# First graph layer of a four-layer graph network: dense sums on two engines, shorter lags, roots for two units at once

### Which function is being tuned?

```python
def _L1_gnn_ref(x, edge_index, W, b):
    src, dst = edge_index
    agg = segment_sum(x[src], dst, num_segments=x.shape[0])
    return relu(agg @ W.T + b)

def _L2_gnn_ref(h, edge_index, ln_gamma, ln_beta, W, b):
    hn = layernorm(h, ln_gamma, ln_beta)
    ...
    cat = concatenate([hn, message], axis=1)
    return cat @ W.T + b

x = layernorm(x + _L1_gnn_ref(x, edge_index, W1, b1))
x = layernorm(x + _L2_gnn_ref(x, edge_index, ln_g, ln_b, W2, b2))
```

### What was edited?

Six things are altered. Of the dense sums, those of odd units move to VectorE. The dense chain's lags fall from 5 to 12 down to 1 to 10, so it begins one place behind the first gathers. Roots and their inverses are taken for two units in one instruction, at every other place. The two-column copy of VectorE becomes a multiplication by ones. The SyncE queue issues a place's load ahead of its stores. ScalarE normalizes a unit one place later than the place in which its pair is inverted, or for the even unit of a pair in the same place.

```diff
+def same_parity(g):
+    return g // 2 + 1
...
-        s_u, s_mv, s_root, s_inv, s_c = sem("u"), ...
+        s_u = (sem("u_even"), sem("u_odd"))
...
                 def load(i, b):
-                    sp.wait_ge(s_u, upto(i, b, RG))
+                    g = RG * i + b
+                    if g >= RG:
+                        sp.wait_ge(s_u[g % 2], same_parity(g - RG))
...
-                turns(sp, U, RG, [(store_acc, 0), (store_bc, 3), (load, 0), (store_c, AL + 3), (store_x3, AL + 7),
-                                  (store_x3T, AL + 8)],
-                      tail=[(U + 7, lambda: store_bc(XI, XK))])
+                turns(sp, U, RG, [(load, 0), (store_acc, 2), (store_bc, 5), (store_c, 4), (store_x3, 9),
+                                  (store_x3T, 10)],
+                      tail=[(U + 9, lambda: store_bc(XI, XK))])
...
-                    if g >= AL:
-                        first(g - AL)
+                    if g and (g - 1) % 2 == 0:
+                        first(g - 1)
...
-                turns(pe, U, RG, [(b_turn, 0), (product, AL + 4), (b_product, 1), (turn, AL + 3), (turn3, AL + 7)],
+                turns(pe, U, RG, [(b_turn, 0), (product, 5), (b_product, 1), (turn, 4), (turn3, 9)],
...
-                    v.tensor_copy(bc[:, k, 0:n, D], got[:, k, 1, 0:n, D])
+                    v.tensor_tensor(bc[:, k, 0:n, D], got[:, k, 1, 0:n, D], K["ones"][:, 0:n], ALU.mult)
...
+                def first(i, b):
+                    g = RG * i + b
+                    if g % 2:
+                        v.wait_ge(s_ald[b], 16 * (i + 1))
+                        v.wait_ge(s_c, upto(i, b, RG))
+                        v.tensor_tensor(u[:, b], x[:, b, :, 0:D], rows_of(K["rb1"][:, :]), ALU.add).then_inc(s_u[1], 1)
...
                 def inverse(i, b):
-                    v.wait_ge(s_root, upto(i, b))
-                    step(v.reciprocal(inv[:, b, :], root[:, b, :]))
-                    v.tensor_tensor(irs[:, b, :], root[:, b, PER:], inv[:, b, 0:PER], ALU.mult)
-                    v.scalar_tensor_tensor(shift[:, b, :], mv[:, b, :, 0], -1.0, inv[:, b, PER:], ...).then_inc(s_inv, 1)
+                    if b % 2:
+                        two = slice(b - 1, b + 1)
+                        v.wait_ge(s_root, upto(i, b))
+                        step(v.reciprocal(inv[:, two, :], root[:, two, :]))
+                        v.tensor_tensor(irs[:, two, :], root[:, two, PER:], inv[:, two, 0:PER], ALU.mult)
+                        v.scalar_tensor_tensor(shift[:, two, :], mv[:, two, :, 0], -1.0, inv[:, two, PER:], ...).then_inc(s_inv, 2)
...
-                turns(v, U, RG, [(walk, 0), (stats, AL + 1), (total, AL + 5), (b_total, 2), (inverse, AL + 2), (b_inverse, 3),
-                                 (inverse2, AL + 6)], step, 7,
+                turns(v, U, RG, [(walk, 0), (first, 1), (stats, 1), (total, 6), (b_total, 2), (inverse, 2), (b_inverse, 3),
+                                 (inverse2, 7)], step, 7,
...
-                turns(act, U, RG, [(b_take, 0), (take, AL + 3), (roots, AL + 1), (b_roots, 2), (rows, AL + 2), (roots2, AL + 5),
-                                   (rows2, AL + 6), (b_rows, 3), (take3, AL + 7)],
+                turns(act, U, RG, [(b_take, 0), (take, 4), (roots, 1), (b_roots, 2), (rows, 3), (roots2, 6),
+                                   (rows2, 8), (b_rows, 4), (take3, 9)],
```

More of the change, by code:

```diff
@@ L1211, in layer1 @@
         s_cst, s_x3st, s_x3Tst = ([sem(f"{n}{b}") for b in range(RG)] for n in ("cst", "x3st", "x3Tst"))
-        s_u, s_mv, s_root, s_inv, s_c = sem("u"), sem("mv"), sem("root"), sem("inv"), sem("c")
+        s_u = (sem("u_even"), sem("u_odd"))
+        s_mv, s_root, s_inv, s_c = sem("mv"), sem("root"), sem("inv"), sem("c")
         s_turn, s_cT, s_mm, s_y, s_mv2 = sem("turn"), sem("cT"), sem("mm"), sem("y"), sem("mv2")
@@ L1267, in first @@
                         pool.wait_ge(s_c, g - RG + 1 + RG)
-                    pool.tensor_tensor(u[:, b], x[:, b, :, 0:D], rows_of(K["rb1"][:, :]), ALU.add).then_inc(s_u, 1)
-                prime(pool, s_u)
+                    pool.tensor_tensor(u[:, b], x[:, b, :, 0:D], rows_of(K["rb1"][:, :]), ALU.add).then_inc(s_u[0], 1)
                 for g in range(U):
@@ L1284, in _ @@
                 gather(pool, got[:, XK, 1, 0, :], K["x1"], K["edge_idx"][:, T - 1, 1:2]).then_inc(s_got[XK], 16)
+                if (U - 1) % 2 == 0:
+                    first(U - 1)
                 for k in range(RG):
@@ L1287, in _ @@
                 gather(pool, lead[:, :], K["accd"][0], K["lead_idx"][:, :]).then_inc(s_lead, 16)
-                for g in range(U - AL, U):
-                    first(g)
                 pool.wait_ge(s_lead, 16)
@@ L1371, in b_total, with b_inverse @@
                     moments(v, step, s_gate, bst[:, k], bmv[:, k], bu[:, k], n).then_inc(s_bmv, 1)
[L1373 to L1377, removed]
-                                           ALU.mult).then_inc(s_binv, 1)
+                def b_inverse(i, k):
+                    if k % 2:
+                        two = slice(k - 1, k + 1)
+                        at = 2 * (RG * i + k - 1)
+                        v.wait_ge(s_broot, upto(i, k))
+                        step(v.reciprocal(binv[:, two, :], broot[:, two, :]))
+                        v.tensor_tensor(K["irs2B"][:, at:at + 4].rearrange("p (k t) -> p k t", k=2), broot[:, two, 2:4],
+                                        binv[:, two, 0:2], ALU.mult)
+                        v.scalar_tensor_tensor(bshift[:, two, :], bmv[:, two, :, 0], -1.0, binv[:, two, 2:4], ALU.mult,
+                                               ALU.mult).then_inc(s_binv, 2)
@@ new lines, in extra_inverse @@
+                def extra_inverse():
+                    at = 2 * (RG * XI + XK)
+                    v.wait_ge(s_broot, upto(XI, XK))
+                    step(v.reciprocal(binv[:, XK, :], broot[:, XK, :]))
+                    v.tensor_tensor(K["irs2B"][:, at:at + 2], broot[:, XK, 2:4], binv[:, XK, 0:2], ALU.mult)
+                    v.scalar_tensor_tensor(bshift[:, XK, :], bmv[:, XK, :, 0], -1.0, binv[:, XK, 2:4], ALU.mult,
+                                           ALU.mult).then_inc(s_binv, 1)
@@ L1380, in stats @@
+                def first(i, b):
[4 more added lines that the diff above has]
+                        v.tensor_tensor(u[:, b], x[:, b, :, 0:D], rows_of(K["rb1"][:, :]), ALU.add).then_inc(s_u[1], 1)
                 def stats(i, b):
-                    v.wait_ge(s_u, upto(i, b))
+                    v.wait_ge(s_u[b % 2], same_parity(RG * i + b))
                     moments(v, step, s_gate, st[:, b], mv[:, b], u[:, b], PER).then_inc(s_mv, 1)
@@ L1384, in inverse @@
                 def inverse(i, b):
-                    v.wait_ge(s_root, upto(i, b))
-                    step(v.reciprocal(inv[:, b, :], root[:, b, :]))
-                    v.tensor_tensor(irs[:, b, :], root[:, b, PER:], inv[:, b, 0:PER], ALU.mult)
-                    v.scalar_tensor_tensor(shift[:, b, :], mv[:, b, :, 0], -1.0, inv[:, b, PER:], ALU.mult, ALU.mult).then_inc(s_inv, 1)
+                    if b % 2:
[3 more added lines that the diff above has]
+                        v.tensor_tensor(irs[:, two, :], root[:, two, PER:], inv[:, two, 0:PER], ALU.mult)
+                        v.scalar_tensor_tensor(shift[:, two, :], mv[:, two, :, 0], -1.0, inv[:, two, PER:], ALU.mult,
+                                               ALU.mult).then_inc(s_inv, 2)
@@ L1400, in inverse2 @@
                 def inverse2(i, b):
-                    v.wait_ge(s_root2, upto(i, b))
-                    step(v.reciprocal(inv2[:, b, :], root2[:, b, :]))
-                    v.scalar_tensor_tensor(shift2[:, b, :], mv2[:, b, :, 0], -1.0, inv2[:, b, :], ALU.mult, ALU.mult).then_inc(s_inv2, 1)
+                    if b % 2:
+                        two = slice(b - 1, b + 1)
+                        v.wait_ge(s_root2, upto(i, b))
+                        step(v.reciprocal(inv2[:, two, :], root2[:, two, :]))
+                        v.scalar_tensor_tensor(shift2[:, two, :], mv2[:, two, :, 0], -1.0, inv2[:, two, :], ALU.mult,
+                                               ALU.mult).then_inc(s_inv2, 2)
                 step(v.memset(acc[:, RG - 1, 1, :], 0.0))
                 prime(v, s_walk, s_bu, s_bmv, s_binv, s_mv, s_inv, s_y, s_mv2, s_inv2)
-                turns(v, U, RG, [(walk, 0), (stats, AL + 1), (total, AL + 5), (b_total, 2), (inverse, AL + 2), (b_inverse, 3),
-                                 (inverse2, AL + 6)], step, 7,
-                      tail=[(U + 4, extra), (U + 6, lambda: b_total(XI, XK, 1)), (U + 7, lambda: b_inverse(XI, XK, 1))])
+                turns(v, U, RG, [(walk, 0), (first, 1), (stats, 1), (total, 6), (b_total, 2), (inverse, 2), (b_inverse, 3),
+                                 (inverse2, 7)], step, 7,
+                      tail=[(U + 4, extra), (U + 6, lambda: b_total(XI, XK, 1)), (U + 7, extra_inverse)])
             @block.scalar
```

(31 more changed lines are left out.)

### What did one profiled run look like?

How to read it: one execution, slowest core, us unless ns; L and a number is a source line. 1 busy time by engine, 2 the same in 40 slices (tenths; PEclk the granted TensorE clock), 3 DMA queues, 4 the chain that set the end, 5 groups by cost and what they waited for, 6 DMA issues and landing times. The chain is left out here.

```text
span 6242.5 us, 88335 instructions
## 1 busy us (share of the span) xinstructions
PE 4197.0 (67%) x20840; PEld 3078.8 (49%) x20840; DVE 3998.3 (64%) x13563; ACT 3486.6 (56%) x8858; POOL 3942.8 (63%) x4450
## 2 busy tenths in 40 slices
PE   1333339997436666799979699976488860188885
PEld 0111125554225555577768588856477750044443
DVE  4444446666758898666644577754588860387776
ACT  0111114445868888788856355546466650088887
POOL 2777767773666676355547466657266657577776
PEclk8555559998557777899989899987699985599998
DMA  5222226544966777699979699976499970144443
GB/s 212 63 63 63 63 64 129 129 132 140 290 203 206 224 221 224 225 330 335 341 267 328 214 357 357 359 236 195 143 322 335 337 240 5 25 135 131 132 131 97
DMA packets 796519, 1248.42 MB, mean 200 GB/s; under 512 B 257432, under 2 KB 401572, under 8 KB 794344
## 3 DMA queue, kind: packets, MB, share of 16 engines
q1 hardware_dynamic: 669832, 1027.99, 49.6%
q0 software_dynamic: 126176, 214.79, 13.2%
HBM read 581.00 MB, written 669.13 MB: 200 GB/s over the span
## 5 line engine op out<-in xcount | busy, mean ns | idle before, releaser
L442 POOL DMA_INDIRECT g_got<-rows,srcb x588 | 579.3, 985 | 520.4 <-DVE g_diff L2135 375.6
L442 POOL DMA_INDIRECT g_seen<-sd,srcb x588 | 567.3, 965 | 250.2 <-issue 192.9
L442 POOL DMA_INDIRECT g_got<-rows,hidx x588 | 601.6, 1023 | 179.2 <-issue 179.2
L2306 PE MATMUL g_pY<-g3w,g_dT 128*128 128x512 f32 (+1 forms) x1568 | 559.2, 512 | 2.6 <-ACT g_heads L2365 2.3
L442 POOL DMA_INDIRECT l_got<-x,edge_idx x393 | 373.3, 950 | 205.1 <-DVE l_bu L1368 99.8
L442 POOL DMA_INDIRECT e_xs<-in_x,e_slot x392 | 386.1, 985 | 119.5 <-issue 119.5
L610 PE MATMUL e_psT<-ident,e_acc 128*128 128x128 f32 x196 | 93.2, 475 | 524.1 <-DVE e_acc L563 524.1
L637 ACT ACTIVATE e_attv<-e_logit,batt 128x1 f32<-128x1 f32 x196 | 57.7, 295 | 674.7 <-DVE e_logit L550 674.7
L2306 PEld LDWEIGHTS g_pY<-g3w,g_dT 128*128 128x128 f32 x1568 | 307.2, 201 | 229.2 <-issue 211.9
L1520 PE MATMUL g_bank<-g2d,g_hx 128*128 128x264 f32 x1568 | 406.0, 388 | 0.0
L2365 ACT ACTIVATE g_heads<-g_pY,g_s 128x128 f32<-128x128 f32 x1176 | 321.0, 391 | 109.4 <-PE g_pY L2306 109.2
(11 more groups left out here) (516 smaller groups left out, 14504.0 us busy)
## 6 DMA issues: line engine op xcount, KB each, us to landing
g_pre<-home_pre SPq DMA_DIRECT2D x198, 264.0 KB
rows<-g_h SPq DMA_DIRECT2D x198, 256.0 KB
rows<-l_hh SPq DMA_DIRECT2D x98, 512.0 KB
turned<-l_hhT SPq DMA_DIRECT2D x98, 512.0 KB
g_hx<-turned SPq DMA_DIRECT2D x98, 512.0 KB
rows<-g_hh SPq DMA_DIRECT2D x98, 512.0 KB
turned<-g_hhT SPq DMA_DIRECT2D x98, 512.0 KB, 5.1
accd<-g_acc SPq DMA_DIRECT2D x196, 256.0 KB
```

Of the source, the lines that this page charges most:

```text
L442: return pool.indirect_dma_start(dst, None, table, bass.IndirectOffsetOnAxis(idx, 0))
L2306: last = pe.matmul(to, dT[:, k % 2, kb, t * P:(t + 1) * P], rhs, start=(kb == 0), stop=(kb == KB - 1))
```

### How fast was the old version?

| what | value |
| --- | --- |
| time, median of 3 runs | 6248.74 us |
| the profiled execution: its time, its span | 6244.32 us, 6242.5 us |
| first gather of the stage | at 1809.95 us |
| walks of places 0 to 4 start | 1816.43, 1821.81, 1826.66, 1831.76, 1836.53 us |
| VectorE's first dense instruction | at 1844.27 us |
| last walk of the stage starts, VectorE's last instruction of the stage starts | 2496.43 us, 2554.51 us |
| VectorE's period without walks (2521.42 to 2526.16 us) | 4.74 us |
| in the place shown below: the sum `bu` starts, its length; next gather starts | 2202.95 us, 0.42 us; 2204.13 us |
| starts of that unit's other three gathers | 2205.39, 2206.65, 2207.90 us |
| gathers from issue to landing, 1900 to 2480 us, median | 3.9 us |
| VectorE's idle time ended by a gather's landing, same stretch | 2.1 us, 4 times |
| ScalarE's idle time ended by TensorE, same stretch | 74.7 us, 77 times |

### What happened to the run time?

New time over old: 0.9962, so close to no change.

The changed kernel took 6226.16 us, the median of 7 runs (6213.93 to 6236.74); the kernel before took 6250.42 us beside it (6245.59 to 6251.91). The ratio is 0.9962, with a 95% interval of 0.9951 to 0.9973: faster by 0.38%, about 24 us.

The account below looks back on a forecast made before the run. VectorE was taken to set the pace in the stage's long middle. From 6248.7 us, 32 us for the middle and 12 us for the ends were subtracted, giving about 6205 us, with 6178 to 6232 holding it 8 times in 10.

Parts of the forecast that it names:

- The ends: Start and tail of the stage: dense work fills VectorE's idle first places, about three places of 4.74 us leave the tail; 12 us.
- The middle: Long middle of the stage, paced by VectorE: net about 0.35 us of 7.1 saved in each of some 92 places; 32 us.
- The sequence: VectorE's work per middle place: paired inversions save about 0.53 us, the new addition costs about 0.33 us on average.
- Pairing two units' inversions: VectorE's three inversions, 1.10 us a place, cost little more than half for two units at once: about 0.53 us goes.
- the addition in every other place: New 512-element VectorE addition in every other middle place: 0.60 us, so about 0.33 us a place with its gap.
- The holding: VectorE's 0.33 us copy looks held by GpSimd's addition; with every other addition left there, about 0.15 us a place goes.
- What was said to limit it: Gathers start after an edge sum and must land two places on; even places lengthen that loop, perhaps halving the 32 us.
- The allowance of half of the 32 us: Some waiting expected in the gather loop of the middle, so the gain there may be half of 32 us.
- The way to the other side: Gather loop absorbs the gain, additions held about 0.3 us a place, ScalarE and VectorE wait: about 6260 us; slower 0.06.

### Why was the prediction right in direction and half off in size?

**What the time came from.** The kernel became faster by 24 us chiefly because the dense chain starts beside the first gathers: the tail behind the last walk shrank from 71.2 to 53.2 us. With the shorter lags and the new queue order alone, everything else as before, the kernel took 6238.31 us, 14 us less than the 6252.64 us of the kernel before beside it. With the rest of the change alone it took 6243.91 us, 9 us less. That the whole came to over half of the 44 us forecast is owed to the ends; the larger term of the forecast brought less than a fifth of itself.

**The ends, forecast 12 us.** Dense work was to fill VectorE's idle first places, and about three places of 4.74 us to leave the tail. The tail behind the last walk lost 18.0 us and the start grew by 2.7: 15.3 us. The mechanism was right and the term a little small.

**The middle, forecast 32 us.** This is the term that was mis-sized: it brought 5.8 us in the profile (626.5 to 620.7 us between the walk of place 9 and the last). VectorE was said to save 0.35 us in each of 92 places: 0.20 us by a shorter sequence, and 0.15 us because its small copy would no longer be held by GpSimd's addition. (Held means that a small VectorE instruction that starts while GpSimd's addition runs does not finish before it.) Two things take time from the middle, holds and waits of VectorE's walk for a gather; the last column is what is left without them. Each row is one execution, in us:

| kernel | middle | held | walks wait for gathers | rest |
| --- | --- | --- | --- | --- |
| before | 626.5 | 16.6 | 5.1 | 604.8 |
| changed | 620.7 | 13.0 | 10.3 | 597.4 |
| changed, edge sum ahead of the dense sum | 620.2 | 12.5 | 8.7 | 599.0 |
| changed, loads one place earlier | 622.8 | 20.7 | 5.1 | 597.0 |
| changed, both | 601.6 | 0.0 | 1.8 | 599.8 |

The four kernels with the same instructions have the same rest within 3 us, so to within those 3 us holds and late gathers are the difference between them. The 5.8 us can be taken apart in the same way, 7.4 + 3.6 - 5.2:

- *The sequence: 7.4 us in place of 18.* The rest fell by 7.4 us (604.8 to 597.4) in 88 places, 0.08 us each. Pairing two units' inversions saved 0.44 us a place for 0.53 forecast; the addition in every other place costs 0.69 us for 0.60. Each is near, but of their difference, 0.20 us a place, less than half was left.
- *The holding: 3.6 us in place of 14.* Half of the additions left GpSimd, but the holds only fell from 16.6 to 13.0 us. The multiplication that replaced the copy is held more rarely and longer, 12 times by 0.7 us where the copy was 70 times by 0.2, and another small product, of 128x4 elements, which was never held in the middle before, is now held 12 times for 3.5 us in all.
- *Late gathers: 5.2 us lost.* VectorE's walks waited 10.3 us for gathers where they had waited 5.1. GpSimd's additions waited 41.4 us for the loads of their dense rows between 1900 and 2440 us, where they had waited for none, and gathers queued behind them.

Neither of the two disturbances goes away by itself. With the loads one place earlier the wait for them vanished and the holds grew: 6232.41 us. With the edge sum moved ahead alone, which frees gather buffers sooner, GpSimd's wait for loads grew to 108.3 us and its late additions held the 128x4 product for 11.5 us: 6230.44 us. With both, the holds were gone and the kernel took 6208.98 us, with a middle 25 us shorter than before. That is most of the 32 us, but not by the forecast's parts: 16.6 of the 25 us are the holds that vanished, 5.0 the shorter sequence and 3.3 the waits.

**What was said to limit it.** The prediction named the loop from edge sum over gathers and landing to the walk two places on, and allowed that half of the 32 us might go there. Waiting at that walk did come. But the wait for loads ahead of it was not seen: the step took for granted that dense rows would be there when GpSimd reached them, though the diff cuts the lead of the load. GpSimd's addition started 11.7 us behind the issue of its load in the median before, and 4.5 us now, with 4.2 us from issue to landing. The short lead alone does not make the 41.4 us: with the shorter lags and nothing else it was 4.3 us, and GpSimd waited 7.2 us for loads. What adds the rest was not singled out. The allowance of half of the 32 us was also too small: 26 us went, and late gathers were the smaller part.

**The way to the other side.** It priced VectorE's additions being held by GpSimd's. The big addition was never the one held (0.68 to 0.70 us in all 49 cases); the small instructions were. With all additions put back on GpSimd the kernel took 6236.54 us and its multiplications were held for 27.7 us, so moving half of them to the fuller engine did no harm (by the medians 10 us of gain, with intervals that overlap). It also named ScalarE and VectorE waiting for each other; between 1900 and 2440 us VectorE's waits for anything but gathers were 2 us together, none of them ended by ScalarE or TensorE.

Why single runs of one kernel differ so much was not settled. The changed kernel's seven runs spread over 23 us, those of the kernel before over 6 us beside them and, in another 23 runs, over 20 us. TensorE's granted clock is not the reason: of those 23 runs 11 had 0.88 and 12 had 0.81 of full speed, with medians of 6251.9 and 6252.9 us.

### What carries over to other kernels?

When the fullest engine's sequence is shortened, look at once at what stood just behind it: here a load, a gather buffer and an instruction of GpSimd that holds VectorE's small ones each stood in the way, and easing one only handed its time to the next. Count a gain that overlaps start and tail apart from a gain per repetition; here the first kind was collected in full, 15.3 us for 12, and the second hardly, 5.8 us for 32. A small instruction can lose more than a large one: what counts is whether it meets the other engine's long instruction. An experiment that frees one small instruction has not removed the holding until the other small ones have been looked at: here it passed from the multiplication to the 128x4 product, and the time stood still (6230.44 us for 6226.16).

### What did the runs show of the hardware that was not expected?

A VectorE multiplication of 128x2 elements with both inputs in SBUF takes 0.15 us free and up to 1.14 us against a GpSimd addition of 128x512, ending 0.02 to 0.03 us behind it in 13 of 13 cases. A product of 128x4 elements with both inputs in SBUF takes 0.16 us free and did the same in 13 cases, up to 0.82 us. A reciprocal of 128x8 elements, which has one input, started within a GpSimd addition 21 times in the middle of the stage and was never lengthened. Turning the copy into a multiplication of two inputs did not take it out of GpSimd's way. By the Trainium skill, page "SBUF — State Buffer", section "Who interferes with whom", a VectorE instruction with two SBUF inputs contends with a GpSimd instruction that reads SBUF, and the one that is second blocks until the first has finished; the 13 cases of the multiplication agree, as each started behind the start of the addition.

It works the other way too. Of the stage's 393 gather instructions 33 last 1.42 to 1.44 us instead of the median 0.94, and each of them starts 0.06 to 0.07 us behind the start of VectorE's new addition (0.69 us). One starts at 2203.00 us, behind the addition of 2202.93 us, and lasts 1.44 us: an addition moved off GpSimd still costs it 0.5 us when the two start together. Another 23 gather instructions overlapped such an addition at other moments and were not lengthened. In the kernel before the longest gather instruction of this stage was 1.10 us.
